# A decoder layer on one core: the stacks of cut heads transposed by DMA instead of TensorE

**Profiler page.** One profiled execution on the slowest core, in us unless ns is written; L12 is line 12 of the kernel. 1 busy time (PEld: TensorE's weight loads), 2 busy tenths in 40 slices (PEclk: granted clock), 3 DMA queues, 4 the chain that ended last, 5 costly groups with the idle time before them and its releaser, 6 DMA issues.

```text
span 358.1 us, 8397 instructions
## 1 busy us (share of the span) xinstructions
PE 324.7 (91%) x3108; PEld 276.4 (77%) x3108; DVE 254.4 (71%) x659; ACT 207.7 (58%) x449; POOL 191.1 (53%) x326
## 2 busy tenths in 40 slices
...
DMA packets 9052, 12.18 MB, mean 34 GB/s; under 512 B 1468, under 2 KB 7324, under 8 KB 9012
## 3 DMA queue, kind: packets, MB, share of 16 engines
...
...
## 4 chain that ended last, share of the span: by engine, by line
PE 79%; DVE 8%; POOL 4%; ACT 4%; issue 3%; DMA 1%; POOLq 0%; DVEq 0%; ACTq 0%
PE bank L978 33%; PE bank L1197 10%; PE bank L1033 7%; PE bank L1120 6%; PE bank L1062 3%; PE bank L1001 3%; PE bank L1132 2%; PE bank L1097 2%; PE bank L1050 2%; PE bank L1184 2%; PE bank L1091 2%; ACT prob L571 2%; PE bank L1098 2%; PE bank L1052 2%; DVE xn L741 1%
## 5 line engine op out<-in xcount | busy, mean ns | idle before, releaser
L571 ACT ACTIVATE prob<-bank 128x384 f32<-128x384 f32 (+1 forms) x128 | 62.2, 556 | 23.9 <-PE bank L1094 12.4
L672 POOL TENSOR_TENSOR act_l<-stage,act_h 128x256 fp32r<-128x256 f32 (+1 forms) x56 | 41.5, 744 | 38.8 <-ACT act_h L604 38.5
L943 DVE SCALAR_TENSOR_TENSOR stage<-stage,bank 128x256 f32<-128x256 f32 (+1 forms) x56 | 23.2, 417 | 39.2 <-ACT stage L590 38.8
L678 POOL TENSOR_TENSOR stage<-stage 128x256 f32<-128x256 f32 x44 | 32.5, 741 | 30.3 <-DVE stage L948 24.4
L604 ACT CAST act_h<-stage 128x256 fp32r<-128x256 f32 (+1 forms) x56 | 22.6, 408 | 33.2 <-PE bank L1197 22.7
L818 DVE TENSOR_REDUCE mx<-bank 128x2 f32<-128x512 f32 x64 | 39.8, 677 | 2.9 <-PE bank L1062 2.8
L590 ACT ACTIVATE stage<-bank 128x256 f32<-128x256 f32 (+1 forms) x56 | 21.6, 388 | 25.5 <-PE bank L978 14.9
L1197 PE MATMUL bank<-wd_h,act_h 128*128 128x256 f32 (+1 forms) x112 | 34.0, 304 | 1.7 <-POOL act_l L672 1.7
L816 DVE TENSOR_REDUCE mx<-bank 128x3 f32<-128x384 f32 x64 | 32.4, 548 | 3.6 <-PE bank L1052 3.5
L978 PE MATMUL bank<-fT_h,wg_h 128*128 128x256 f32 (+1 forms) x112 | 34.1, 305 | 0.5 <-DVE fT_l L749 0.5
L1033 PE MATMUL bank<-identb,stack 128*96 128x128 bf16 x384 | 29.5, 231 | 4.8 <-DVE stack L448 3.4
...
## 6 DMA issues: line engine op xcount, KB each, us to landing
...
x_res<-in_x SPq DMA_DIRECT2D x4, 256.0 KB, 4.7
rot<-in_ctxT ACTq DMA_DIRECT2D x4, 256.0 KB, 2.7
out<-x_res SPq DMA_DIRECT2D x4, 256.0 KB, 2.2
...
```

The costliest lines, as they stand in the source:

```text
L571: A.activation(prob[:, prob_turn[kind + "_s", b, h], 0:width], banks[kind + "_s", b, h][:, 0:width], ACT.Exp, scale=HD ** -0.5)\
L672: L.tensor_tensor(act_p[1][0:r, m % 2], act[0:r, m % 2], act_p[0][0:r, m % 2], ALU.subtract).then_inc(al_ready.sem, 1)
L678: L.tensor_tensor(act[:, n % 2], act[:, n % 2], cb[:, c // 2 % 2, c % 2 * S:(c % 2 + 1) * S], ALU.mult).then_inc(fc_ready.sem, 1)
L943: V.scalar_tensor_tensor(part, part, 1.0, g, ALU.add, ALU.mult).then_inc(fa_ready.sem, 1)
```

**Starting point.**

- time, median of 3 runs: 359.88 us (359.69 to 360.05)
- profiled execution: its own time, its span: 359.89 us, 358.1 us
- granted TensorE clock, mean: 0.988
- TensorE busy: 324.7 us (91%)
- VectorE, ScalarE, GpSimd busy: 254.4, 207.7, 191.1 us
- TensorE's share of the chain that ended last: 79%
- DMA, whole program: 12.18 MB, mean 34 GB/s

**Reference program.**

```python
x = x + _L0_attn_ref(_layernorm(x), ...)      # rope, causal softmax, projection, RMS norm
x = x + _L0_xattn_ref(_layernorm(x), ctx_2048, ...)
x = x + _L0_ffn_ref(_layernorm(x), ...)

# cross attention: the image part of the context is all of it (IMG_LEN 257 > 256)
q = rms_norm(linear(x, q_w, q_b), norm_q_w).reshape(B, L, NH, HD)
k_img = rms_norm(linear(ctx_img, k_img_w, k_img_b), norm_k_img_w).reshape(B, -1, NH, HD)
v_img = linear(ctx_img, v_img_w, v_img_b).reshape(B, -1, NH, HD)
scores = jnp.einsum('bqhd,bkhd->bhqk', q, k) * scale
probs = jax.nn.softmax(scores, axis=-1)
out = jnp.einsum('bhqk,bkhd->bqhd', probs, v)
```

**Patch.** The stacks of the cross queries, the cross keys and the self queries of batches 1 to 3 (11 of 12 such stacks) are turned by transposing DMAs issued by SyncE, straight from `stack` to `QT` or `KT_x`. The self keys (`self_Tk`) and batch 0's self queries (`self_T`) stay on TensorE. One stack takes four transfers of 128 tokens by 8 heads of 128 columns, numbered 0 to 3: token tile 0 with the first and the second half of the heads, then token tile 1 with both. The first transfer of a half waits for the last scores of that half in the core before.

`stack` gets 128 columns a head instead of 96; the last 32 are set to -1 once, by VectorE, so that the DMA also writes the rows of ones that the scores need in `KT_x`. The scores read 99 rows (`SK`) instead of 128. Places for probabilities go from 6 to 5. `PLAN` and `BANKS` are new as a whole: all five orders differ from before.

```diff
+SK = SW + 3
-PSLOTS = 6
+PSLOTS = 5
...
+class Turned:
+    def __init__(self, step, half, sem):
+        self.sem, self.batches, self.before = sem, [b for name, number, b in tokens("sync") if name == step and number == half], {}
+    def __contains__(self, b):
+        return b in self.batches
+    def __call__(self, b):
+        return self.sem, 32 * (self.batches.index(b) + 1)
+    def wait_free(self, e, b):
+        if self.before[b] is not None:
+            e.wait_ge(*self.before[b])
...
-        stack = sb("stack", [P, TT, NH, SW], BF16)
+        stack_all = sb("stack", [P, TT, NH * P], BF16)
+        stack = stack_all[:].rearrange("p t (h c) -> p t h c", c=P)[:, :, :, 0:SW]
...
+        turned = {st: [Turned(st[:-1] + "D", half, sem(f"{st}_turned{half}")) for half in range(2)] for st in moved}
...
+        for st in turned:
+            for half in range(2):
+                for b in turned[st][half].batches:
+                    turns, this = (cross, ("x", b)) if st == "ctx_T" else (cores, (st[:-2], b))
+                    i = turns.index(this)
+                    turned[st][half].before[b] = banks.ready(turns[i - 1][0] + "_s", turns[i - 1][1], (half + 1) * NH // 2 - 1) if i else None
...
+            def turn(st):
+                dst, which = GROUPED[st]
+                def step(b, n):
+                    t, half = divmod(n, 2)
+                    h0 = half * NH // 2
+                    if t == 0:
+                        turned[st][half].wait_free(sp, b)
+                    sp.wait_ge(*low_ready[which](b, t + 1))
+                    sp.dma_start_transpose(dst[:, h0:h0 + NH // 2, t * P:(t + 1) * P], stack_all[:, t, h0 * P:(h0 + NH // 2) * P])\
+                        .then_inc(turned[st][half].sem, 16)
+                return step
...
-            L.memset(QT[SW:P].bitcast(F32), 0.0).then_inc(pool_const, 1)
...
+            V.memset(stack_all[:].bitcast(F32), minus_one_twice).then_inc(stack_const, 1)
...
             def self_max(b, h):
...
-                    e.wait_ge(*QTs_ready[g % 2](b, g // 2 + 1))
+                    e.wait_ge(*group_ready("self_T", b, g))
...
-                        kT = KT_x[:, h]
-                        e.matmul(ps[:, 0:S], kT[:, 0:P], QT[:, h, :], start=True, stop=True, skip_group_check=True)
-                        ins = e.matmul(ps[:, S:2 * S], kT[:, P:S], QT[:, h, :], start=True, stop=True, skip_group_check=True)
+                        kT, qT = KT_x[0:SK, h], QT[0:SK, h]
+                        e.matmul(ps[:, 0:S], kT[:, 0:P], qT, start=True, stop=True, skip_group_check=True)
+                        ins = e.matmul(ps[:, S:2 * S], kT[:, P:S], qT, start=True, stop=True, skip_group_check=True)
```

More of the change, by code:

```diff
@@ L41 @@
     "tensor": """
[L42 to L73, removed]
@@ L141 @@
[L141 to L149 removed]
+        ln0_T.0 qkv0.0 qkv1.0 self_Tk.0 self_T0.0 self_T1.0 self_T2.0 self_T3.0 self_m0.0 self_m1.0 self_m2.0 self_m3.0 self_m4.0 ln0_T.1 self_m5.0
@@ new lines @@
+        self_m6.0 self_m7.0 self_m8.0 self_m9.0 qkv0.1 self_m10.0 self_m11.0 self_m12.0 qkv1.1 self_nm0.0 ctx_k.0 self_m13.0 self_m14.0 self_m15.0
+        ctx_v.0 self_s0.0 self_s1.0 self_s2.0 self_s3.0 self_s4.0 self_nm1.0 self_s5.0 self_s6.0 self_s7.0 self_v0.0 self_s8.0 self_s9.0 self_v1.0
+        self_s10.0 self_s11.0 self_s12.0 self_s13.0 self_s14.0 self_s15.0 self_v2.0 self_v3.0 self_o0.0 self_o1.0 self_Tk.1 self_m0.1 self_m1.1
+        self_y.0 self_m2.1 self_m3.1 self_m4.1 self_m5.1 self_m6.1 ln0_T.2 ctx_k.1 self_proj.0 self_m7.1 self_m8.1 self_m9.1 self_m10.1 self_m11.1
@@ new lines @@
+        qkv0.2 qkv1.2 self_m12.1 self_nm0.1 self_m13.1 self_m14.1 self_m15.1 self_s0.1 ln1_T.0 self_s1.1 self_s2.1 self_s3.1 self_s4.1 self_s5.1 xq.0
+        self_s6.1 self_s7.1 self_nm1.1 self_v0.1 self_v1.1 self_s8.1 self_s9.1 self_s10.1 self_s11.1 self_s12.1 self_s13.1 self_s14.1 self_s15.1
+        self_Tk.2 self_v2.1 self_v3.1 self_o0.1 x_m0.0 x_m1.0 self_o1.1 x_m2.0 x_m3.0 x_m4.0 x_m5.0 x_m6.0 x_m7.0 x_m8.0 x_m9.0 x_m10.0 x_m11.0
+        x_m12.0 x_m13.0 self_y.1 x_m14.0 x_m15.0 x_nm0.0 self_proj.1 x_s0.0 x_s1.0 x_nm1.0 x_s2.0 x_s3.0 x_s4.0 x_s5.0 x_s6.0 x_s7.0 x_v0.0 x_s8.0
@@ new lines @@
+        x_s9.0 x_s10.0 x_s11.0 x_s12.0 x_v1.0 x_s13.0 x_s14.0 x_s15.0 x_v2.0 x_v3.0 ctx_v.1 self_m0.2 self_m1.2 ln0_T.3 self_m2.2 self_m3.2 self_m4.2
+        x_o0.0 x_o1.0 ctx_k.2 self_m5.2 self_m6.2 self_m7.2 self_m8.2 x_y.0 qkv0.3 qkv1.3 self_nm0.2 self_m9.2 self_m10.2 x_proj.0 self_s0.2 self_s1.2
+        self_s2.2 self_s3.2 ln1_T.1 self_s4.2 self_s5.2 self_s6.2 self_v0.2 self_s7.2 xq.1 self_v1.2 self_m11.2 self_m12.2 self_m13.2 self_m14.2
+        ln2_T.0 self_m15.2 F0.0 F1.0 self_nm1.2 gl.0 F2.0 F3.0 D0.0 self_s8.2 self_s9.2 D1.0 self_s10.2 self_s11.2 self_s12.2 self_s13.2 self_s14.2
@@ new lines @@
+        D2.0 self_s15.2 self_Tk.3 self_v2.2 cpt.0 self_v3.2 cb0.0 F4.0 x_m0.1 x_m1.1 x_m2.1 x_m3.1 self_o0.2 self_o1.2 F5.0 x_m4.1 D3.0 x_m5.1 x_m6.1
+        x_m7.1 cb1.0 F6.0 x_m8.1 F7.0 D4.0 x_nm0.1 x_m9.1 x_m10.1 x_m11.1 x_m12.1 self_y.2 cb2.0 F8.0 x_m13.1 D5.0 x_m14.1 x_m15.1 x_s0.1 F9.0 x_s1.1
+        x_s2.1 x_s3.1 cb3.0 D6.0 x_nm1.1 F10.0 x_v0.1 F11.0 x_s4.1 x_s5.1 x_s6.1 x_s7.1 x_s8.1 x_s9.1 D7.0 x_s10.1 x_s11.1 D8.0 x_v1.1 D9.0 x_s12.1
+        x_s13.1 D10.0 x_v2.1 x_s14.1 x_s15.1 cb4.0 F12.0 x_v3.1 ctx_v.2 x_o0.1 x_o1.1 self_m0.3 self_m1.3 self_m2.3 self_m3.3 self_m4.3 self_m5.3
@@ new lines @@
+        F13.0 self_m6.3 self_m7.3 self_m8.3 self_m9.3 cb5.0 x_y.1 self_proj.2 self_m10.3 self_nm0.3 self_m11.3 self_m12.3 D11.0 self_m13.3 self_m14.3
+        self_m15.3 D12.0 ctx_k.3 self_s0.3 self_s1.3 self_nm1.3 x_proj.1 self_s2.3 self_s3.3 self_s4.3 self_s5.3 self_s6.3 self_s7.3 self_v0.3 D13.0
+        ln1_T.2 self_s8.3 self_s9.3 self_v1.3 self_s10.3 ln2_T.1 xq.2 self_s11.3 F0.1 self_v2.3 gl.1 self_s12.3 self_s13.3 self_s14.3 F1.1 F2.1 F3.1
+        self_s15.3 D0.1 self_v3.3 D1.1 self_o0.3 self_o1.3 cpt.1 D2.1 cb0.1 x_m0.2 x_m1.2 x_m2.2 x_m3.2 F4.1 self_y.3 x_m4.2 x_m5.2 x_m6.2 x_m7.2 F5.1
@@ new lines @@
+        x_m8.2 cb1.1 D3.1 self_proj.3 x_m9.2 x_nm0.2 x_m10.2 x_m11.2 F6.1 x_m12.2 x_m13.2 F7.1 x_m14.2 x_m15.2 x_s0.2 D4.1 x_s1.2 x_s2.2 D5.1 x_s3.2
+        x_s4.2 x_nm1.2 x_s5.2 cb2.1 x_s6.2 x_s7.2 x_v0.2 F8.1 F9.1 x_s8.2 x_v1.2 x_s9.2 x_s10.2 x_s11.2 x_s12.2 ln1_T.3 x_s13.2 x_s14.2 x_s15.2 D6.1
+        x_v2.2 D7.1 cb3.1 D8.1 cb4.1 x_v3.2 xq.3 x_o0.2 x_o1.2 cb5.1 F10.1 x_y.2 F11.1 F12.1 x_proj.2 F13.1 D9.1 D10.1 ctx_v.3 D11.1 ln2_T.2 x_m0.3
+        x_m1.3 x_m2.3 x_m3.3 x_m4.3 D12.1 x_m5.3 x_m6.3 x_m7.3 D13.1 x_m8.3 x_m9.3 x_m10.3 x_m11.3 F0.2 x_m12.3 x_nm0.3 x_m13.3 F1.2 x_m14.3 x_m15.3
@@ new lines @@
+        F2.2 gl.2 x_s0.3 F3.2 x_nm1.3 x_s1.3 x_s2.3 x_s3.3 x_s4.3 x_s5.3 D0.2 x_v0.3 x_s6.3 x_s7.3 D1.2 x_s8.3 x_s9.3 x_s10.3 x_v1.3 x_s11.3 x_s12.3
+        x_s13.3 cpt.2 D2.2 cb0.2 cb1.2 x_v2.3 cb2.2 cb3.2 cb4.2 cb5.2 F4.2 D3.2 x_s14.3 F5.2 x_s15.3 F6.2 x_v3.3 D4.2 F7.2 x_o0.3 x_o1.3 F8.2 D5.2
+        x_y.3 D6.2 F9.2 x_proj.3 D7.2 D8.2 F10.2 F11.2 D9.2 F12.2 F13.2 ln2_T.3 D10.2 D11.2 F0.3 D12.2 gl.3 F1.3 D13.2 F2.3 D0.3 F3.3 D1.3 cpt.3 D2.3
+        cb0.3 F4.3 F5.3 cb1.3 F6.3 D3.3 F7.3 D4.3 D5.3 cb2.3 F8.3 D6.3 F9.3 D7.3 cb3.3 F10.3 D8.3 F11.3 D9.3 cb4.3 F12.3 D10.3 F13.3 D11.3 cb5.3 D12.3
@@ new lines @@
+        D13.3""",
+    "vector": """
+        ln0s.0 ln0n.0 ln0s.1 ln0_T.0 qkv0.0 qkv1.0 const.0 self_Tk.0 self_T0.0 self_T2.0 ln0n.1 self_m0.0 self_m1.0 self_m2.0 self_m3.0 self_m4.0
+        ln0_T.1 self_m5.0 self_m6.0 self_m7.0 qkv0.1 self_m8.0 self_m9.0 self_nm0.0 self_m10.0 self_m11.0 self_m12.0 self_m13.0 self_m14.0 self_m15.0
+        ctx_k.0 ln0s.2 qkv1.1 self_nm1.0 ctx_v.0 ck_norm.0 self_v0.0 self_v1.0 self_v2.0 self_v3.0 self_d0.0 self_o0.0 self_d1.0 self_Tk.1 self_o1.0
+        self_m0.1 self_m1.1 ln0n.2 self_m2.1 self_y.0 self_m3.1 self_m4.1 self_m5.1 self_m6.1 ln0s.3 self_m7.1 self_m8.1 ln0_T.2 self_m9.1 self_m10.1
+        self_m11.1 qkv0.2 self_proj.0 qkv1.2 self_add.0 self_nm0.1 ln1s.0 self_m12.1 self_m13.1 self_m14.1 ln1n.0 self_m15.1 ln1_T.0 xq.0 self_nm1.1
+        self_v0.1 xq_norm.0 self_v1.1 xq_rest0.0 xq_rest1.0 xq_low0.0 xq_low1.0 ctx_k.1 self_Tk.2 self_v2.1 ck_norm.1 self_v3.1 self_d0.1 x_m0.0
+        x_m1.0 x_m2.0 x_m3.0 self_o0.1 x_m4.0 x_m5.0 x_m6.0 self_d1.1 x_m7.0 x_m8.0 self_o1.1 x_m9.0 x_m10.0 x_m11.0 x_m12.0 self_y.1 x_nm0.0 x_m13.0
+        x_m14.0 x_m15.0 x_nm1.0 x_v0.0 x_v1.0 x_v2.0 ln0n.3 x_v3.0 ctx_v.1 self_m0.2 self_m1.2 self_m2.2 self_m3.2 x_d0.0 self_m4.2 x_o0.0 x_d1.0
+        ln0_T.3 x_o1.0 self_m5.2 self_m6.2 self_m7.2 self_proj.1 qkv0.3 self_nm0.2 self_add.1 x_y.0 ln1s.1 qkv1.3 self_m8.2 ln1n.1 self_m9.2
+        self_m10.2 x_proj.0 ln1_T.1 ln2s.0 self_v0.2 xq.1 ln2n.0 self_m11.2 self_m12.2 self_m13.2 self_m14.2 ln2_T.0 self_m15.2 xq_norm.1 self_v1.2
+        lg.0 xq_rest0.1 xq_rest1.1 Fa0.0 self_nm1.2 r0.0 xq_low0.1 Fb0.0 Fa1.0 xq_low1.1 Fb1.0 ctx_k.2 r1.0 Fa2.0 Fb2.0 r2.0 r3.0 Fa3.0 r4.0 r5.0
```

(53 more changed lines are left out.)

143 lines of the change are left out of this document (51 added, 92 removed).

**Estimate beforehand.** The prediction took TensorE to bound the kernel where the change acts, busy 324.66 of 358 us. Removing 25.8 us of transposes gave 334 us, and 11 us lost at hand-overs made it 345 us, range 335 to 361.

**Outcome.** Slower: a run takes 0.52% more time than it did.

The kernel took 361.9 us (median of 7 runs, 360.91 to 363.26), against 359.94 us before in the same comparison. The ratio is 1.0052, 95% interval 1.0027 to 1.0076: slower by half a per cent. 345 us was predicted, in a range of 335 to 361.

A forecast was written before the change was run, and what follows sets the result against it.

The forecast's parts named there:

- From 80 us on, what leaves TensorE's list comes off the end: After the first 80 us TensorE is saturated, so work removed there shortens the kernel, if nothing new makes it wait.
- 270.4 us of 278: TensorE's busy time in the 278 us after the first 80 us, leaving it idle for under 8 us.
- 20.8 us: Saving from key and query transposes leaving TensorE after the first 80 us, where it was taken as saturated.
- the 5.0 us of transposes before 80 us: Saving from some 66 transposes leaving TensorE in the first 80 us.
- 76 ns a transpose: TensorE time taken for each transpose of the stacks and self keys, used to size the saving.
- 11 us for hand-overs: Loss at seven changes of attention core, some 1.5 us each, as new maxima wait for transfers after the old core's last score.
- The fifth place costs little: Five probability places instead of six were to cost little where ScalarE has slack; no size given.
- 25.8 predicted: Whole saving in us from transposes leaving TensorE, early and saturated parts together, giving 334 us before hand-over losses.
- The case that was named for a slower end: Transposing transfers run one after another at 4.7 us, 9.4 us a hand-over, kernel 372 us; slower by over 0.2% had chance 0.17.

**Why the prediction was wrong.**

**The main cause.** TensorE's transposes were never worth what their busy time said, and the new orders gave back more than they were worth. With the transposes and their copies left out, nothing in their place and the old orders kept, the kernel took 353.7 us against 360.0: 6.3 us. The same without transfers in the new orders, with five places for probabilities in place of six, took 362.4 us: 8.7 us given back, of which about 3 go with the place. In these orders the transfers add nothing on top that is clear of noise: the changed kernel took 361.9 us. So 360.0 - 6.3 + 8.7 - 0.5 = 361.9, where the last 0.5 us lies within the noise of the comparisons.

**The step that failed first: "From 80 us on, what leaves TensorE's list comes off the end".** It was read from a busy share, 270.4 us of 278, and 20.8 us were booked for it; the 5.0 us of transposes before 80 us were added in full without a reason, though TensorE is busy for only 54 of those 80 us. Taken out, all of them together gave 6.3 us. Of the early ones the run without transposes in the old orders shows what they gave: the first score of batch 1's self attention starts 1.0 us earlier. Ahead of it TensorE waits as long as ever, 3.5 us for the maxima where it had waited 3.4 us for the stack (the kernel before, then this run):

```profile
79.85 1.94 PE L1033 MATMUL bank<-identb,stack 128*96 128x128 bf16 x16 [3.43 <-DVE stack L448]
81.58 0.42 PE L1091 MATMUL bank<-mask_k,identb 128*128 128x256 bf16 x1
```

```profile
80.55 0.39 PE L1194 MATMUL bank<-mask_k,identb 128*128 128x256 bf16 x1 [3.54 <-DMA QT<-mT]
```

Where TensorE looked full, the busy share misled. A matmul's record is longer than the room it takes. In the run without transposes in the old orders, eight maxima matmuls in a row stand in the timeline of TensorE like this:

```profile
86.76 1.05 PE L1165 MATMUL bank<-KT_x,QT 96*128 96x256 bf16 x8
```

Eight take 1.05 us together; one alone is 0.27 us. So they follow one another every (1.05 - 0.27) / 7 = 0.11 us, and each time the stream breaks off up to 0.16 us (0.27 - 0.11) of waiting is counted as busy. Joined busy time hid such waits. What TensorE waited for is argued from durations, and no run made it faster: VectorE's row maxima (0.68 us a cross head, VectorE busy 10.97 of 11 us in one stretch of the kernel before) and ScalarE's exponentials (0.60 us a cross head) would set the pace of the attention cores, with TensorE's transposes and FFN filling in. The Trainium skill, "Perfetto Trace Analysis", section "Identifying the Most-Contended Engine", calls matmul busy share a poor measure of how near its roofline TensorE is, because matmuls are pipelined. The trace agrees that the share misleads: a stretch before, 98% busy with 127 matmuls, was still 94% busy with 112 when the transposes were left out. The term "76 ns a transpose" was mis-sized in the same way: it divided joined busy time, waits included, by the count. Eight in a row take 0.61 us in the kernel before, the one shown alone 0.22 us, so they follow each other every (0.61 - 0.22) / 7 = 0.056 us, and the 352 that left are about 20 us by this estimate, not 25.8; the rest of the way to 6.3 us is waiting that took their place.

```profile
136.84 0.22 PE L1033 MATMUL bank<-identb,stack 128*96 128x128 bf16 x1
...
141.31 0.61 PE L1033 MATMUL bank<-identb,stack 128*96 128x128 bf16 x8
```

**The term that was put on the wrong thing: 11 us for hand-overs.** Each change of attention core was to cost 1.5 us, as the new core's maxima wait 5 to 6 us for transfers behind the old core's last score. That estimate of the wait was near: an issue takes 1.30 us and the data are there 2.8 us after its start, so the last of three transfers in a row lands after 2 x 1.30 + 2.8 = 5.4 us. But this does not cost TensorE time where it was looked for. The new orders put other work there, and with every transfer taken out the time stays at 362.4 us.

**What was not priced: the orders.** In the orders before, the maxima of one core (VectorE) ran beside the scores of the core before it (ScalarE). In the new ones a core's maxima come behind the last score of the core before, as `QT` must be free for the transfer, so in the first cores, before there is FFN work to fill in, TensorE waits for one engine at a time. ScalarE's timeline in the first cross core of the changed kernel:

```profile
107.16 2.06 ACT L640 ACTIVATE prob<-bank 128x512 f32<-128x512 f32 x4 [0.47 <-PE bank L1187]
110.05 2.06 ACT L640 ACTIVATE prob<-bank 128x512 f32<-128x512 f32 x4 [0.83 <-PE bank L1187]
112.87 1.57 ACT L640 ACTIVATE prob<-bank 128x512 f32<-128x512 f32 x3 [0.75 <-PE bank L1187]
```

Four exponentials, then a wait until the values matmuls have freed their places, then four more. With six places this kernel took 359.7 us, about 3 us less by the ratios (0.9967 against 1.0052). "The fifth place costs little" was therefore wrong too. And between 100 and 118 us the other engines have nothing to overlap it with; the kernel before, then the changed one:

```profile
100.00:118.00 18.00, 18.00 (x191) 14.94 (x191) 15.41 (x39) 12.89 (x26) 12.79 (x24) 1.00 0.06 17
```

```profile
100.00:118.00 18.00, 14.51 (x133) 8.95 (x134) 5.50 (x14) 10.19 (x23) 3.50 (x11) 0.91 0.39 66
```

VectorE is busy 5.5 us instead of 15.4, TensorE executes 133 matmuls instead of 191.

**The clock goes with it.** The granted clock was at its lower level (1.2 GHz) in five stretches of the first 105 us, against two before. One began at 65.6 us, 1.7 us into the 5.6 us (63.9 to 69.5 us) in which TensorE was idle until the maxima had landed. VectorE had them ready at 65.5 us, and their own transfer took to 69.5; the transposing transfers in front of it were all issued by 65.2. Among ten runs without transfers in the new orders, those with a mean clock of 0.965 or above took 359.0 to 359.9 us, those at 0.943 or below 362.4 to 363.6. So some 3 us of the 8.7 go with the clock; whether the clock makes the time or the idle stretches make both was not tested. At 0.965 to 0.975 in both, the new orders are still some 6 us longer than the old ones (359.0 to 359.9 against 352.9 to 353.9). How the 8.7 us divide between places, overlap and clock was not separated further, as they feed one another.

**What held.** The transposes left TensorE as counted (25.1 us of busy time against 25.8 predicted), and 256 KB land about as fast transposed as plain: 2.8 us, where plain transfers of that size took 2.2 (output), 3.0 (context) and 7.2 us (`x`, at the start) in the same run. The Trainium skill, "Advanced Engine Details and Errata", section "X-Bar Transpose (TRN2)", says that such transfers are as fast as regular ones; for the landing the trace agrees. The case that was named for a slower end, 372 us with 9.4 us a hand-over through transfers of 4.7 us one after another, did not come: the median landing was 2.8 us.

**What stays open.** Whether other orders, made for transfers of four a stack but with cores that overlap, would keep some of the 6.3 us, and whether orders made for a TensorE without transposes would gain more than 6.3 us. In the old orders with eight transfers a stack the kernel took 398.6 us, 44.9 us more than without any, but that doubled the issues; the old orders with four were not tried.
